# A changed front, a third catch-up and a new end in a kernel that quantises a convolution and a dense layer

## The edit

- The front: GpSimd no longer waits for VectorE's rounding of the matrix ahead of the splits of tiles 3 and 4; ScalarE rounds blocks 4 to 7 of the matrix, VectorE blocks 2 and 3 alone. The pairs 2 and 3 of the matrix come later in the lists of all engines: `k_levels(2)` follows `column_max(3)`, `k_levels(3)` follows `column_max(4)`, and the last `k_turn` comes a step later. Their loads stand behind the first four windows, and the loads of `x` rows move by a step.
- The bias is loaded spread over all partitions by one transfer of the SyncE queue, in place of a row that TensorE spreads; its maximum is found by VectorE after the first `column_max`, and ScalarE makes its levels after the window of tile 4.
- Steps: `LATE` is 5 in place of 4, with three catch-ups in place of two, and a ring of 6 buffers for `y` in place of 5.
- The levels of all tiles are made by VectorE; before, from tile 28 on, ScalarE made half of them.
- The end: tile 29 (`ACT_T`) is scaled by its row scale on ScalarE, and GpSimd multiplies by the column scales and adds the bias, for both halves. VectorE adds the bias to the first half of tile 30, which GpSimd added before; `out_scale(LAST - 1)` stands ahead of `maximum_last(0)`.

```diff
--- before.py
+++ after.py
@@ -26,15 +26,15 @@
 NH = HALF // BLOCKS
 JH = HALF // P
 TINY = 2.0 ** -126
-LAG, LATE, CATCH_UP = 2, 4, (10, 16)
-XWIN, XSPLIT, LEVELS, YRING, ORING, RSRING = 4, 3, 6, 5, 6, 8
+LAG, LATE, CATCH_UP = 2, 5, (10, 15, 20)
+XWIN, XSPLIT, LEVELS, YRING, ORING, RSRING = 4, 3, 6, 6, 6, 8
 KB = F // P
 K_INT = 4
-ACT_K = (0, 1, 5, 7)
-DVE_K = (2, 3, 4, 6)
-WHOLE = 28
+ACT_K = (0, 1, 4, 5, 6, 7)
+DVE_K = (2, 3)
 WARM = 2
 LAST = TILES - 1
+ACT_T = LAST - 2
 
 
 def build(nc, xw, xr, wt, cond_t, cw_t, cond_bias, ker, bias, out):
@@ -73,7 +73,7 @@
         k_int = sb("k_int", [P, K_INT, Q * P], I16)
         k_scale_b = sb("k_scale_b", [P, F], F32)
         kq = sb("kq", [P, Q, F], BF16)
-        b_row = sb("b_row", [1, F], F32)
+        b_row = sb("b_row", [P, F], F32)
         b_stat = sb("b_stat", [P, 4], F32)
         b_int = sb("b_int", [P, F], I16)
         bq = sb("bq", [P, F], F32)
...
@@ -147,7 +146,10 @@
             return [t for t in seconds(k - 2) if t < LAST]
 
         def pool_adds(t, h):
-            return t < LAST and (h == 1 or t > LAST - 3)
+            return h == 1 and t < LAST and t != ACT_T
+
+        def but_act(t):
+            return t + 1 - (t >= ACT_T)
 
         def dense_bank(t, h):
             return conv_ps[:, (LAST + 1) % 2, h, :] if t == LAST - 1 else dense_ps[:, h, :]
@@ -183,10 +185,11 @@
             load_k(0)
             load_k(1)
             load_xwin(1)
+            load_xwin(2)
+            sp.dma_start(b_row[:], bias.partition_broadcast(P)).then_inc(s["b_in"], 16)
+            load_xwin(3)
             load_k(2)
-            load_xwin(2)
             load_k(3)
-            load_xwin(3)
 
             def load_x(t):
                 at = t % ORING
@@ -207,8 +210,8 @@
             for k in range(1, second_step(LAST) + 3):
                 if XWIN <= k + XWIN - 1 < TILES:
                     load_xwin(k + XWIN - 1)
-                if there(k - 2):
-                    load_x(k - 2)
+                if there(k - 3):
+                    load_x(k - 3)
                 for t in outs(k - 1):
                     store(t)
             store_last()
@@ -232,7 +235,7 @@
 
             def split(t):
                 wait(pool, "hi_made", t + 1)
-                wait(pool, "k_rounded_dve", {1: 2, 3: 3, 4: 4}.get(t, 0))
+                wait(pool, "k_rounded_dve", 2 if t == 1 else 0)
                 wait(pool, "conv_made", t - XSPLIT + 1)
                 at = t % XSPLIT
                 pool.tensor_tensor(x_lo[:, at].rearrange("p n b -> p (n b)"),
@@ -241,11 +244,21 @@
                                    ALU.subtract).then_inc(s["lo_made"], 1)
 
             def add_bias(t, h):
-                wait(pool, f"scaled{h}", t + 1)
+                wait(pool, f"scaled{h}", but_act(t))
                 wait(pool, "b_made", 1)
                 pool.tensor_tensor(y[:, t % YRING, half(h)], y[:, t % YRING, half(h)],
                                    bq[:, half(h)], ALU.add
-                                   ).then_inc(s["biased1" if h else "biased0_pool"], 1)
+                                   ).then_inc(s["biased1"], 1)
+
+            def scale_and_add(t):
+                for h in range(2):
+                    to = y[:, t % YRING, half(h)]
+                    pool.wait_ge(s["scaled_act"], h + 1)
+                    pool.tensor_tensor(to, to, k_scale_b[:, half(h)], ALU.mult
+                                       ).then_inc(s["scaled_pool"], 1)
+                    pool.wait_ge(s["scaled_pool"], h + 1)
+                    pool.tensor_tensor(to, to, bq[:, half(h)], ALU.add
+                                       ).then_inc(s["biased_pool"], 1)
 
             def add_x(t):
                 at = t % ORING
@@ -265,12 +278,13 @@
                             add_bias(t, h)
                 if there(k + 2):
                     split(k + 2)
+                if k == LAST:
+                    scale_and_add(ACT_T)
                 for t in outs(k):
                     add_x(t)
 
         @block.scalar
         def _(act):
-            act.dma_start(b_row[:], bias.unsqueeze(0)).then_inc(s["b_in"], 16)
             act.dma_start(condt[:], cond_t).then_inc(s["cond_in"], 16)
             act.dma_start(cwt[:], cw_t).then_inc(s["cond_in"], 16)
             act.dma_start(cbias[:], cond_bias.unsqueeze(0)).then_inc(s["cond_in"], 16)
@@ -314,7 +328,7 @@
 
             def bias_levels():
                 act.wait_ge(s["b_inv_made"], 1)
-                act.activation(b_int[:], bias_ps, ACT.Copy, scale=b_stat[:, 2:3]
+                act.activation(b_int[:], b_row[:], ACT.Copy, scale=b_stat[:, 2:3]
                                ).then_inc(s["b_rounded"], 1)
                 act.wait_ge(s["b_rounded"], 1)
                 act.activation(bq[:], b_int[:], ACT.Copy, scale=b_stat[:, 1:2]
@@ -328,17 +342,13 @@
                          turn_ps[:].rearrange("b j (q o) -> b j q o", q=Q)
                          ).then_inc(s["a_made"], 1)
 
-            def round_levels(t):
-                at = t % 2
-                if t < WHOLE:
-                    return
-                wait(act, "inv_made", t + 1)
-                wait(act, "a_turned", t - 1)
-                for n in range(NS // 2, NS):
-                    ins = act.activation(a_int[:, at, n * BLOCKS:(n + 1) * BLOCKS],
-                                         conv_cols(at)[:, n, :], ACT.Copy,
-                                         scale=inv8[:, at, n:n + 1])
-                ins.then_inc(s["a_rounded"], 1)
+            def scale_rows(t, h):
+                wait(act, f"dense_made{h}", t + 1)
+                wait(act, "picked_made", t + 1)
+                wait(act, "o_made", t - YRING + 1)
+                act.activation(y[:, t % YRING, half(h)], dense_ps[:, h, :], ACT.Copy,
+                               scale=row_scale[:, t % RSRING:t % RSRING + 1]
+                               ).then_inc(s["scaled_act"], 1)
 
             def quantise(t):
                 wait(act, "y_inv_made", t + 1)
...
@@ -369,31 +378,33 @@
             round_x(3)
             take_levels(1)
             round_x(4)
+            bias_levels()
+            take_levels(2)
+            round_x(5)
+            k_round(4)
             k_round(5)
             k_take(5)
-            round_levels(2)
-            take_levels(2)
+            take_levels(3)
             k_take(6)
-            round_x(5)
+            round_x(6)
+            k_round(6)
             k_round(7)
-            round_levels(3)
             k_take(7)
+            take_levels(4)
             k_take(8)
-            take_levels(3)
             k_take(9)
-            round_x(6)
-            round_levels(4)
-            for k in range(5, second_step(LAST) + 2):
+            round_x(7)
+            for k in range(6, second_step(LAST) + 2):
                 if there(k - 1):
                     take_levels(k - 1)
                 if there(k + 2):
                     round_x(k + 2)
-                for t in outs(k)[:1]:
+                if k == LAST:
+                    scale_rows(ACT_T, 0)
+                for t in outs(k):
                     quantise(t)
-                if there(k):
-                    round_levels(k)
-                for t in outs(k)[1:]:
-                    quantise(t)
+                if k == LAST:
+                    scale_rows(ACT_T, 1)
             quantise_last()
 
         @block.tensor
@@ -406,10 +417,6 @@
 
             pe.wait_ge(s["ident_made"], 1)
             warm_up()
-            pe.wait_ge(s["b_in"], 16)
-            for h in range(2):
-                pe.matmul(dense_ps[:, h, :], ones[0:1, :], b_row[:, half(h)], start=True, stop=True
-                          ).then_inc(s["b_spread"], 1)
             pe.wait_ge(s["cond_made"], 1)
             pe.matmul(small_ps[:, 0:C], cond2[:].rearrange("d p n -> d (p n)"), cwt[:],
                       start=True, stop=False)
...
@@ -479,7 +484,7 @@
                 if t < LAST - 1:
                     wait(pe, "scaled1" if h else "biased0", t)
                 elif t == LAST:
-                    wait(pe, f"scaled{h}", t - 1)
+                    pe.wait_ge(s["scaled_act"], h + 1)
                 if t == 0:
                     pe.wait_ge(s["k_taken"], len(K_USERS) * (h + 1) // 2)
                 for q in range(Q):
...
@@ -523,8 +526,8 @@
             conv(0)
             k_turns(0, 2)
             conv_start(1)
+            spread_max(0)
             k_turns(3, 4)
-            spread_max(0)
             conv_rest(1)
             turn_levels(0)
             conv_start(2)
@@ -535,20 +538,26 @@
             conv_start(3)
             spread_max(2)
             conv_rest(3)
-            k_turn(5)
             turn_levels(2)
             dense(1, 0)
-            k_turn(6)
             conv_start(4)
             spread_max(3)
             conv_rest(4)
-            k_turns(7, 8)
+            k_turn(5)
             turn_levels(3)
+            k_turn(6)
+            dense(2, 0)
+            conv_start(5)
```

(94 more changed lines are left out.)

## The program it belongs to

```python
def fake_quant(x, bits, axis):
    bound = 2 ** (bits - 1) - 1
    absmax = max(abs(x), axis, keepdims=True)
    scale = absmax / bound            # 1 where absmax is 0
    return round(clip(x / scale, -bound, bound)) * scale

v = conv1d(x, weight, padding=4, groups=4)
v = v + (cond_128 @ c_weight.T)[:, :, None] + fside_S_0[None, :, None]
xq = fake_quant(v, 8, axis=-1)                 # one scale for each row of 1024
kq = fake_quant(ffn_kernel, 8, axis=0)         # one scale for each column
y = xq @ kq + fake_quant(ffn_bias, 16, axis=-1)
out = x + fake_quant(y, 8, axis=-1)
```

## Baseline

| | |
|---|---|
| time, median of 3 runs | 287.91 us (285.89 to 289.47) |
| the profiled execution's own time | 288.39 us |
| its span in the profile | 286.7 us |
| TensorE (PE) busy | 259.6 us, 91% of the span |
| VectorE (DVE) busy | 223.6 us, 78% |
| GpSimd (POOL) busy | 193.9 us, 68% |
| ScalarE (ACT) busy | 158.2 us, 55% |
| loads and stores | 55.52 MB, mean 194 GB/s |

### One profiled run, no edit

The page is one execution under the profiler, slowest core; times in us unless marked ns, Lnnn a source line. Parts: engine busy times, 40 slices in busy tenths (PEclk is TensorE's granted clock), DMA queues, the critical chain, the costliest instruction groups (busy, mean ns, idle before and its releaser), DMA issues.

```text
span 286.7 us, 4113 instructions
## 1 busy us (share of the span) xinstructions
PE 259.6 (91%) x1376; PEld 168.1 (59%) x1376; DVE 223.6 (78%) x449; ACT 158.2 (55%) x168; POOL 193.9 (68%) x104
## 2 busy tenths in 40 slices
PE   7899584899999999999999999999999999999800
PEld 2487353666666666656666666666666666666400
DVE  1777828257888888878899878999888888777774
ACT  3686324422555555535595545865555555755652
POOL 0633113234588888887899869899888888855883
PEclk9599959589999999999999999999999999999985
DMA  6995240812055756664566766668666665344424
GB/s 223 413 394 203 100 148 0 296 56 90 0 210 179 245 191 226 215 221 146 205 218 230 248 196 220 220 213 287 235 214 216 217 213 175 146 147 146 150 106 186
DMA packets 15657, 55.52 MB, mean 194 GB/s; under 512 B 1939, under 2 KB 1939, under 8 KB 15636
## 3 DMA queue, kind: packets, MB, share of 16 engines
q1 hardware_dynamic: 15344, 55.19, 54.5%
q10 hardware_dynamic: 292, 0.07, 0.1%
HBM read 38.47 MB, written 16.78 MB: 193 GB/s over the span
## 4 chain that ended last, share of the span: by engine, by line
POOL 46%; issue 37%; DVE 2%; POOLq 0%; ACT 0%; DVEq 0%
POOL x_lo L238 22%; POOL y L246 14%; POOL o_sb L254 10%; DVE o_sb L706 1%; DVE y_max L697 0%; DVE dense_ps L630 0%; ACT y_int L357 0%; DVE y L639 0%; DVE last_max L714 0%; DVEq L41 0%; POOLq L132 0%; POOLq L253 0%; DVE y_scale L685 0%; DVE y_inv L688 0%; DVE y_max L720 0%
## 5 line engine op out<-in xcount | busy, mean ns | idle before, releaser
L486 PE MATMUL dense_ps<-kq,a_t 128*128 128x512 bf16 x496 | 118.0, 382 | 0.0
L238 POOL TENSOR_TENSOR x_lo<-xwin,x_hi 128x1032 fp32r<-128x1032 f32 x32 | 76.4, 2390 | 52.7 <-ACT x_hi L297 29.6
L254 POOL TENSOR_TENSOR o_sb<-y,o_sb 128x1024 f32<-128x1024 f32 x31 | 73.9, 2386 | 24.3 <-ACT y L349 24.3
L486 PEld LDWEIGHTS dense_ps<-kq,a_t 128*128 128x128 bf16 x496 | 48.2, 102 | 45.9 <-issue 1.8
L327 ACT CAST a_t<-turn_ps 128x1024 bf16<-128x1024 int16 x32 | 32.4, 1012 | 68.1 <-PE turn_ps L472 68.1
L644 DVE TENSOR_REDUCE small_ps<-conv_ps 128x8 f32<-128x1024 f32 x32 | 39.4, 1232 | 28.1 <-PE conv_ps L429 28.0
L346 ACT ACTIVATE y_int<-y,y_inv 128x1024 int16<-128x1024 f32 x31 | 35.6, 1147 | 26.2 <-DVE y_inv L688 26.2
L429 PE MATMUL conv_ps<-x_lo,w_hi 128*128 128x512 f32 x128 | 37.2, 414 | 7.9 <-POOL x_lo L238 7.9
L246 POOL TENSOR_TENSOR y<-y,bq 128x512 f32<-128x512 f32 x33 | 41.9, 1274 | 3.0 <-DVE y L630 3.0
L697 DVE TENSOR_REDUCE y_max<-y 128x1 f32<-128x1024 f32 x31 | 37.5, 1210 | 2.0 <-POOL y L246 2.0
L674 DVE TENSOR_TENSOR a_int<-conv_ps,inv 128x1024 int16<-128x1024 f32 (+1 forms) x32 | 37.1, 1158 | 0.0
(11 more groups left out here) (67 smaller groups left out, 197.4 us busy)
## 6 DMA issues: line engine op xcount, KB each, us to landing
xwin<-x_windows SPq DMA_DIRECT2D x32, 516.0 KB, 4.6
o_sb<-x_rows SPq DMA_DIRECT2D x32, 512.0 KB, 4.3
out<-o_sb SPq DMA_DIRECT2D x31, 512.0 KB, 2.9
k_raw<-ffn_kernel SPq DMA_DIRECT2D x4, 1024.0 KB, 11.0
w_raw<-taps SPq DMA_DIRECT2D x2, 256.0 KB, 3.0
out<-o_sb SPq DMA_DIRECT2D x2, 256.0 KB, 2.7
condt<-cond_t ACTq DMA_DIRECT2D x1, 32.0 KB
cwt<-c_weight_t ACTq DMA_DIRECT2D x1, 32.0 KB
```

Of the source, the lines that this page charges most:

```text
L238: pool.tensor_tensor(x_lo[:, at].rearrange("p n b -> p (n b)"), xwin[:, t % XWIN, :], x_hi[:, at].bitcast(F32).rearrange("p n b -> p (n b) ...
L254: pool.tensor_tensor(o_sb[:, at, :], y[:, t % YRING, :], o_sb[:, at, :], ALU.add).then_inc(s["o_made"], 1)
L486: mm = pe.matmul(dense_bank(t, h), a_t[:, t % LEVELS, q].rearrange("b j o -> b (j o)"), kq[:, q, half(h)], start=(q == 0), stop=(q == Q - 1))
```

## Forecast, written ahead of the run

TensorE was taken to set the pace from the sixth tile on, with gain or loss only in front and end: 287.9 - 11.4 (front) + 0.5 (end) = 277.0 us, 8 in 10 between 272.5 and 284 us.

## On the chip

The kernel now needs 4.9% less time.

The changed kernel takes 273.59 us (median of 4 runs, 272.61 to 274.38), the kernel before 287.23 us beside it. The ratio is 0.9507 with a 95% interval of 0.945 to 0.9565: faster by 13.6 us. The profiled execution's span is 272.5 us, 14.2 us less than before.

A forecast was written before the change was run, and what follows sets the result against it.

The forecast's parts named there:

- GpSimd's wait for VectorE's rounding of matrix blocks: Front, splits of tiles 3 and 4: GpSimd waits 12.4 us, TensorE then 7.9 us for the splits; the change removes it.
- TensorE sets the pace from the sixth tile on, and the steady part keeps its length: Steady part: TensorE busy all 54.00 us at full clock, VectorE 46.77 us; no work taken from TensorE, so length should stay.
- the half product put off: Front: one half product of TensorE moves to later, about 1.8 us, subtracted from the front's gain.
- The front gives 11.4 us, by the removed wait and the spread pairs: Up to tile 6's convolution: start moves from 69.23 us to 56 us, less 1.8 us put off, giving 11.4 us.
- The clock of 0.63: Front: TensorE said to run at 0.63 of its clock around the delayed splits of tiles 3 and 4.
- The new places of the pairs: Front: matrix pairs spread over a longer stretch in which TensorE has tiles to work on; no separate size given.
- The end costs 0.5 us: Last tiles: VectorE still waits for GpSimd's last bias add before finishing tile 31; the end taken as 0.5 us longer.
- GpSimd's passes for tile 29: End: four passes (5.0 us) in place of two, while tile 30's two bias adds of 2.49 us become one.
- The rival at 290.5 us: Front and end: ScalarE's chained roundings cost as much as the removed wait, tile 29 adds 2.5 us; slower over 2%: 0.03.

## Looking back

### Why the prediction was right

The forecast was 277 us; the changed kernel took 273.6 us in place of 287.2 us, inside the stated 272.5 to 284 us and near the lower end. The main cause of the measured 13.6 us is the one that was forecast: GpSimd's wait for VectorE's rounding of matrix blocks, ahead of the splits of tiles 3 and 4, which kept TensorE from finishing two convolutions and then had it work at half clock. With that wait alone removed from the kernel before, the time fell from 287.5 us to 278.4 us, 9.1 us of the 13.6 us; in the traces that one line shortens the stretch between the convolutions of tiles 3 and 6 from 39.53 to 31.35 us, by 8.2 us. In the trace before, TensorE waited 7.9 us for the two splits and then worked 12.9 us at 0.50 to 0.56 of its clock; in the changed kernel no wait for those splits is left and its clock is 1.00 from 20 us to the convolution of tile 6.

- **TensorE sets the pace from the sixth tile on, and the steady part keeps its length.** Right: a regular step is 7.34 us in both traces, and from the convolution of tile 6 to that of tile 31 the changed kernel differs only by the 2.3 us of the half product put off.
- **The front gives 11.4 us, by the removed wait and the spread pairs.** The mechanism is right, the term was too small: the traces show 13.3 us at the convolution of tile 31. The convolution of tile 6 was placed at 56 us and came at 53.6 us, while the half product put off cost 2.3 us with its wake and not 1.8 us. About 1 us of the difference is the turn of the second half of the matrix scales: it takes 1.05 us at full clock, and 2.08 us in the trace before, whose durations the placement used. Another 0.5 us stands already at the convolution of tile 3 (29.16 us in place of 29.70 us), but that is chance as far as these traces show: three of the old start reach it at 28.19 to 29.83 us, five of the new at 28.42 to 29.16 us. For the rest the runs don't show which wait was placed too long. The clock of 0.63 that the prediction read "around them" is that of 48 to 62 us, around the second split alone; behind the first it was 0.56.
- **The new places of the pairs have a share of their own.** With VectorE's passes over pairs 2 and 3 back in their old places the changed kernel took 277.1 us, 3.5 us more. The prediction named these places and gave them no figure. The shares don't add up to the whole: in the new order, the wait put back a tile later cost only 1.8 us (277.6 us against 275.7 us with the same engine rounding). Between the convolutions of tiles 3 and 6 the traces read 39.53 us before, 31.35 us without the wait, 28.27 us with the two roundings on ScalarE too, and 24.42 us in the changed kernel, which does a half product less there (1.7 to 2.3 us). The other order of loads and the new way of the bias, and the third catch-up with the half product put off, were not run alone.
- **The end costs 0.5 us.** This step failed, in sign; the total came near all the same, as the term is small: from the start of the last convolution to the end it is 29.83 us before and 28.97 us now, and with the new front and the old end 29.8 us again. The prediction counted GpSimd's passes for tile 29 rightly, one more in all, but priced them by their sum, without where they start; they start 2.5 us sooner, in a gap of 3.72 us in which GpSimd stood idle, so its last bias add ends 0.8 us sooner. In time, 274.0 us against 273.6 us, the difference is too small to be told.
- **The rival at 290.5 us: ScalarE's roundings, chained behind the turns, hold TensorE at half clock, and GpSimd's list for tile 29 adds 2.5 us at the end.** Neither happened. TensorE's clock is 1.00 from 20 us to the convolution of tile 6, and it waits there 1.0 us in all for ScalarE's takes of the matrix and its scales. With VectorE rounding blocks 4 and 6 in the changed kernel it took 275.7 us, 2.1 us more: its pass of 0.75 us stretches to 1.96 us beside a split on GpSimd. So in the new order the move of the roundings to ScalarE is a gain of its own, where the prediction saw only a risk. In the old order dropping the wait gave its 9.1 us with the roundings still on VectorE.

The prediction's gain was 10.9 us (11.4 less 0.5); the times show 13.6 us and the spans of the two profiled executions 14.2 us. Against the spans it had 1.9 us too little for the front and 1.4 us too little for the end, both on the same side.

### What to carry to other kernels

A wait that keeps two engines out of each other's way can cost little on the engine that waits and much on the one behind it: look at what the third engine does then, and add the time that it works at half clock after it. Here one line was worth 9.1 us where the meeting that it avoided lengthens a pass by 1.3 us; moving one side to an engine that wasn't slowed (ScalarE) was worth another 2.1 us in the new order. A long pass that prepares later work belongs behind the short chain that the pacing engine waits for in this step (two passes of 2.3 us ahead of the levels cost 3.5 us), and extra work on an engine near the end is priced by where its idle gap lies, not by its sum: here one pass of 1.27 us more ended 0.8 us sooner.

### What the runs showed of the hardware that was not expected

VectorE's rounding of 128x1024 from float to int16, 0.75 us alone, took 2.01 us and 1.96 us when it began under a subtraction on GpSimd, ending 0.55 us after that one, while GpSimd's instruction kept its 2.4 us.

The three small conditioning loads of ScalarE's queue were there 3.4 us earlier once the bias row no longer stood ahead of them, though the last of them was issued only 0.5 us earlier (1.72 us in place of 2.23 us). All traces show it: ScalarE first uses them at 7.76 to 8.13 us in the three with the old start, and at 4.69 to 4.94 us in the five with the new. ScalarE's first use of them, before and in the changed kernel:

```profile
8.13 0.30 ACT L286 COPY cond<-condt 128x128 f32<-128x128 f32 x1 [3.37 <-DMA cbias<-cond_bias]
```

```profile
4.75 0.30 ACT L300 COPY cond<-condt 128x128 f32<-128x128 f32 x1 [0.27 <-DMA cbias<-cond_bias]
```

Before, that last load was issued after the first large matrix load had been (2.18 us), and now ahead of it; that the matrix load held it up is likely, but no run tested it. The first convolution starts at 8.84 us in place of 12.51 us, and by tile 3 only 0.5 us of that is left, less than the traces of the old start differ by among themselves; in between, VectorE's first pass over the matrix waits 2.29 us for its load and ends at 12.49 us, in place of 13.62 us before. The Trainium skill ("DMA: Bandwidth & Descriptors", Issuing engines are not separate DMA queues) says that loads of all issuing engines run on the same 16 DMA engines and interleave; the 3.4 us would fit that.
